# A four-layer transformer step on one core: expert rows fetched in portions, routing with four product banks, ternary comparisons on 32-bit copies

## The chip, the core and the metric

One core of a Trainium2 chip runs the whole program: TensorE (PE, with its weight loads as PEld), VectorE (DVE), ScalarE (ACT), GpSimd (POOL) and SyncE (SP), which issues most transfers. Times are device microseconds of one launch; lower is better. A profiled execution gives one trace; its span runs from its first to its last instruction.

## What is computed

2048 tokens of width 256 (32 sequences of 64) go through four layers, each added to its input after a layer norm:

```python
x = x + _L0_xattn_ref(_layernorm(x), ctx_1024, ...)   # 16 heads of 16
x = x + _L0_ffn_ref(_layernorm(x), ...)               # 8 experts, 2 for each token
x = x + _L1_xattn_ref(_layernorm(x), ctx_1024, ...)   # 16 heads of 128, q and k through an RMS norm
x = x + _L1_ffn_ref(_layernorm(x), ...)               # weights rounded to -1, 0, 1 times a scale of 64
```

The second layer takes, for each token, the two largest of eight gate logits, runs both experts (`silu(g) * u`, inner width 176) and adds their outputs with weights that sum to one. In the third, `q` and `k` are multiplied by the inverse root of their mean square for each head before the scores. The fourth layer's weights are `clip(round(w / scale), -1, 1) * scale`, where `scale` is the mean absolute value of 64 neighbours in bfloat16.

## The kernel before

There are four stages, one for each layer, with a barrier between them. The change touches the second (`experts`) and the third (`attention_wide`). A sum in full precision is split into a high and a low part wherever float32r matmuls are used: ScalarE copies the high part out of PSUM and VectorE subtracts it from the whole for the low one.

**Routing**, the first part of `experts`, works on 16 tiles of 128 tokens in four groups. For each group: `norm` and `norm_apply` on VectorE (L1142, L1147, L1153) with `norm_root` on GpSimd between them (L1341, L1345); `turn_x` and `gate_logits` on TensorE (L930, L940); `choose` on VectorE (L1161 to L1200), which finds the two experts, counts them and works out the shares with an exponential of ScalarE (`gate_odds`, L1069); `rank` on TensorE (L951 to L956); `route` on VectorE (L1206 to L1218), which gives each token its two rows in a scratch tensor in HBM; and `scatter` on GpSimd (L1352), eight indirect transfers for each group. Beside this run the products of value and output weights of the next stage, four heads for each group: TensorE writes one of two banks (L971), ScalarE copies it twice, as high part (L1074) and whole into `staged` (L1077), and GpSimd subtracts (`products_low`, L1358). The order on each engine is written out by hand. On GpSimd it is three `norm_root`, `scatter(0)`, `products_low(0)`, the tables, `norm_root(3)`, then `scatter(g)` and `products_low(g)` for g = 1 to 3. ScalarE has `products_out(g)` ahead of `gate_odds(g + 1)`. SyncE waits for all scatters before it loads the first block.

**Blocks**, the second part, are 39 blocks of 128 sorted rows. In each step r, all engines take one part of some block: `turn_hidden`, `turn_block`, `hidden`, `output` on TensorE (L1030, L1004, L1016, L1043); `gate_up`, `hidden_low`, `block_low` on VectorE (L1282 and L1287, L1293, L1274). Two side jobs are woven in: the first 32 steps split the next stage's weights (ScalarE L136, GpSimd L1414), and from r = 4 on the fourth layer's weights are made ternary in 16 pieces of 128x256, one in two steps. `round_piece` (GpSimd, L1385) rounds a piece to bfloat16; `sum_piece` (VectorE, L1300) sums absolute values over 64; `scale_piece` (GpSimd, L1392, L1396, L1401) makes the scale and two bounds; `compare_piece` (VectorE) compares with four instructions at L1307 and four at L1311; `ternary_piece` (GpSimd, L1407) multiplies by the scale. Rounding and comparing fall in even steps, sum and scale in odd ones.

**Wide attention** has 64 units: 16 tiles by four groups of four heads. `pipeline` gives every engine a list of (lag, function): in step r a function works on unit r minus lag. Its `lead` is how many times eight steps are unrolled ahead of the loop. In each step, ScalarE squares q and k (L1735), VectorE sums the squares (L1788), `root` on GpSimd takes the power -0.5 (L1884, once for q and once for k), and VectorE multiplies (`normalise`, L1804), which empties the PSUM bank for TensorE's next `project` (L1652 for q, L1659 for k). Each tile's first unit also adds the two expert outputs to x (L1824) and takes the layer norm (L1832, L1836, L1893, L1895, L1844). Their rows come by two indirect transfers of GpSimd (`fetch_rows`, L1919) behind copies of their addresses and shares (L1912, L1915). GpSimd's list is

```python
pipeline(pool, UNITS, PER, [(0, fetch), (3, root), (1, split_ctx), (0, layer_norm_root), (5, scale_probs)], 1)
```

so all of `fetch` stands at the head of every fourth step, ahead of `root`, and `scale_probs` (L1877), which waits for VectorE's reciprocal (L1796), at its end.

## Time and profile before

| what | us |
|---|---|
| median of three runs | 1017.6 (1017.17 to 1019.91) |
| the profiled execution | 1018.23 |
| its span | 1016.5 |
| PE busy in the span | 808.0 |
| DVE busy | 667.3 |
| POOL busy | 537.8 |
| ACT busy | 493.1 |

Busy time is a sum over stages with different limits; register and branch instructions and the issue of transfers are not in it. Matmuls are pipelined and their ends are modelled. In a row of the timeline "x6" means six instructions merged, and the bracket is the idle time of the engine before them with what ended it. A row of the stretches gives for each engine the busy us and the number of instructions, then the granted TensorE clock as a share of 2.4 GHz.

### The profile page before, as it was taken

The page shows a single profiled execution, that of the slowest core. Times are in us where ns is not written, and L with a number is a line of the kernel's source. Part 1 is how long each engine was busy: PE and PEld are TensorE (multiplying, and loading weights), DVE is VectorE, ACT ScalarE, POOL GpSimd, SP SyncE. Part 2 cuts the span into 40 slices and gives each one's busy share as a digit, 9 for nine tenths or more (in the row PEclk, how much of TensorE's full clock was granted, in tenths as well). Part 3 has the DMA queues.
Part 4 walks back from the last instruction along what each step waited for, and adds up shares of the span by engine and source line. Part 5 has one row for each costly group of instructions (what it writes and reads, how often), then busy time and mean ns, then how long its engine had stood idle before and what let it go on. Part 6 is the DMA issues. An engine that isn't in the chain of part 4 may idle for free. (4 is left out here: it accounts for less than half of the span.)

```text
span 1016.5 us, 21269 instructions
## 1 busy us (share of the span) xinstructions
PE 808.0 (79%) x5992; PEld 670.9 (66%) x5992; DVE 667.3 (66%) x1650; ACT 493.1 (49%) x1107; POOL 537.8 (53%) x822
## 2 busy tenths in 40 slices
PE   2789998835538889388889898888889988966997
PEld 2567676635427777267777777777777777755886
DVE  4578888634226888267667677767766777625884
ACT  2467777502224554145455554545455555514664
POOL 6589988615653554255454544555545445304664
PEclk9989999855559999689999999999999999968999
DMA  3723433374233233200111101110011111001221
GB/s 113 191 93 141 173 120 147 151 279 181 76 127 111 94 95 90 77 14 22 30 34 39 39 29 39 39 38 26 23 39 39 34 34 46 7 6 51 68 77 52
DMA packets 67035, 78.32 MB, mean 77 GB/s; under 512 B 15131, under 2 KB 59423, under 8 KB 66211
## 3 DMA queue, kind: packets, MB, share of 16 engines
q1 hardware_dynamic: 59282, 51.44, 16.1%
q10 hardware_dynamic: 4624, 17.83, 4.4%
q0 software_dynamic: 3072, 8.39, 2.6%
q8 instruction: 25, 0.41, 0.2%
q14 instruction: 32, 0.25, 0.1%
HBM read 42.11 MB, written 35.52 MB: 76 GB/s over the span
## 5 line engine op out<-in xcount | busy, mean ns | idle before, releaser
L1884 POOL TENSOR_TENSOR w_rnorm<-w_ssq,minus_half 128x4 f32<-128x4 f32 x128 | 128.4, 1014 | 24.9 <-DVE w_ssq L1788 21.9
L1652 PE MATMUL w_q_ps<-w_weights,w_xnt 128*128 128x512 f32 x384 | 107.9, 417 | 25.7 <-DVE w_qn L1804 24.6
L1877 POOL TENSOR_TENSOR w_pn<-w_probs,w_rsums 128x256 f32<-128x256 f32 x64 | 39.2, 613 | 154.7 <-DVE w_rsums L1796 154.7
L1707 PE MATMUL w_o_ps<-w_weights,e_weights 128*128 128x256 f32 x768 | 109.8, 294 | 1.4 <-DVE e_weights L1812 1.4
L1707 PEld LDWEIGHTS w_o_ps<-w_weights,e_weights 128*128 128x128 f32 x768 | 98.2, 195 | 1.7 <-DVE e_weights L1812 1.7
L1652 PEld LDWEIGHTS w_q_ps<-w_weights,w_xnt 128*128 128x128 f32 x384 | 67.9, 190 | 47.2 <-DVE w_qn L1804 28.5
L1788 DVE TENSOR_REDUCE w_ssq<-w_squares 128x4 f32<-128x516 f32 x128 | 84.2, 686 | 22.4 <-ACT w_squares L1735 20.2
L1804 DVE TENSOR_TENSOR w_qn<-w_q_ps,w_rnorm 128x512 f32<-128x512 f32 x64 | 44.3, 692 | 69.8 <-POOL w_rnorm L1884 60.0
L1756 ACT CAST e_weights<-w_y_ps 128x512 fp32r<-128x512 f32 x64 | 37.6, 588 | 97.4 <-PE w_y_ps L1696 97.4
L1812 DVE TENSOR_TENSOR e_weights<-w_y_ps,e_weights 128x512 fp32r<-128x512 f32 x64 | 43.8, 684 | 39.8 <-ACT e_weights L1756 39.1
L679 POOL TENSOR_TENSOR n_kb<-n_kt,n_mask 128x512 f32<-128x512 f32 x64 | 64.8, 1041 | 6.2 <-ACT n_kt L516 6.2
L1735 ACT ACTIVATE w_squares<-w_q_ps 128x512 f32<-128x512 f32 x64 | 38.4, 599 | 43.2 <-PE w_q_ps L1652 42.2
L1659 PE MATMUL w_k_ps<-w_weights,w_cts 128*128 128x512 f32 x192 | 56.3, 402 | 0.0
L1016 PE MATMUL e_wide_ps<-e_weights,e_xbt 128*128 x234 | 50.5, 354 | 3.2 <-issue 1.7
L1669 PE MATMUL w_t_ps<-ident,w_pn 128*128 128x128 f32 x128 | 28.0, 301 | 30.3 <-POOL w_pn L1877 27.5
L670 POOL TENSOR_TENSOR n_pn<-n_probs,n_rsums 128x768 f32<-128x768 f32 (+1 forms) x32 | 39.4, 1251 | 22.8 <-DVE n_rsums L621 22.8
L1696 PE MATMUL w_y_ps<-w_pt,w_cdup 64*128 64x128 f32 x512 | 46.8, 302 | 0.1
L1741 ACT COPY w_pt<-w_t_ps 128x256 f32<-128x256 f32 x64 | 23.8, 372 | 47.2 <-PE w_t_ps L1669 47.2
L1043 PE MATMUL e_o_ps<-e_weights,e_ht 88*128 x234 | 36.7, 292 | 12.0 <-DVE e_ht L1293 11.8
L1804 DVE TENSOR_TENSOR w_kn<-w_k_ps,w_rnorm 128x512 f32<-128x512 f32 x64 | 44.3, 692 | 2.4 <-POOL w_rnorm L1884 1.1
L1016 PEld LDWEIGHTS e_wide_ps<-e_weights,e_xbt 128*128 128x128 f32 x234 | 39.1, 198 | 9.4 <-issue 8.9
L1746 ACT ACTIVATE w_qt<-w_turn_ps,w_gains 128x512 f32<-128x512 f32 x64 | 44.0, 688 | 0.3 <-PE w_turn_ps L1677 0.3
(245 smaller groups left out, 2146.9 us busy)
## 6 DMA issues: line engine op xcount, KB each, us to landing
rows_scratch<-n_zeros ACTq DMA_DIRECT2D x17, 1024.0 KB, 4.5
e_xb<-rows_scratch SPq DMA_DIRECT2D x39, 128.0 KB, 2.1
rows_scratch<-e_yb SPq DMA_DIRECT2D x39, 128.0 KB, 1.7
n_xt<-in_x_dram SPq DMA_DIRECT2D x16, 128.0 KB, 2.3
n_xres<-in_x_dram SPq DMA_DIRECT2D x16, 128.0 KB, 2.1
x_scratch<-n_xres SPq DMA_DIRECT2D x16, 128.0 KB, 1.7
ternary<-x_scratch SPq DMA_DIRECT2D x4, 512.0 KB, 6.1
w_weights_raw<-in_w_wo_dram SPq DMA_DIRECT2D x1, 2048.0 KB
```

The lines of the kernel that those rows point to most:

```text
L670: pool.tensor_tensor(pn[:, :, first:end], probs[:, :, first:end], rsums[:, kind, :, None].to_broadcast([P, HEADS, end - first]), ALU.mult) ...
L679: pool.tensor_tensor(kb[:, u.m % 2, c, b], kt[:, c, None, b * SEQ:(b + 1) * SEQ].to_broadcast([P, HC, SEQ]), mask[:, :, None].to_broadcast ...
L1016: mm = pe.matmul(wide_ps[s % 2][:, 0:GU], xbt[:, s % 2, a, k, :], w1[:, b, bass.ds(expert_of[s], 1), k * GU:(k + 1) * GU].rearrange("p e n ...
L1652: mm = pe.matmul(q_ps[:], xnt[:, a, k, :], wq[:, b, k, cols], start=(a + b + k == 0), stop=(b == 1 and k == DK - 1))
L1659: mm = pe.matmul(k_ps[:], cts[:, s, a, :], wk[:, b, cols], start=(a + b == 0), stop=(b == 1))
L1696: mm = pe.matmul(y_ps[:, par, 0:PAIRS, b * SEQ:(b + 1) * SEQ], cdup[rows, s, b, :], pt[rows, :, b * SEQ:(b + 1) * SEQ], start=True, stop=True)
L1707: mm = pe.matmul(o_ps[:, 0:DIM], y[:, a, h, :], w.product(b, q * QUAD + h), start=(q + h + a + b == 0), stop=(q == NQ - 1 and h == QUAD - ...
L1746: act.activation(qt[:, u.m % 2], turn_ps[:], ACT.Copy, scale=gains[:, 2:3]).then_inc(qt_out, 1)
L1788: dve.tensor_reduce(ssq[:, i, :], squares[:, i], X, ALU.add).then_inc(ssq_made, 1)
L1804: dve.tensor_tensor(out[:, u.m % 2, :].rearrange("p (h d) -> p h d", h=QUAD), ps[:].rearrange("p (h d) -> p h d", h=QUAD), rnorm[:, i, :, ...
L1812: dve.tensor_tensor(y_by_bank(1), y_ps[:, :, 0:PAIRS, :], f32(y_by_bank(0)), ALU.subtract).then_inc(y_lo, 1)
L1884: pool.tensor_tensor(rnorm[:, i, :], ssq[:, i, :], minus_half[:].to_broadcast([P, QUAD]), ALU.pow).then_inc(rnorm_made, 1)
```

## The change

In `attention_wide`, `fetch` goes to the end of GpSimd's list and is cut by unit: the copies in a tile's first step, one transfer in the second and one in the third. All other lags grow by four, on all engines, so the rows are asked for four steps ahead of their use, and `lead` becomes 2. In routing, the products get four banks (the first is also the blocks' `o_ps`); ScalarE copies only the high part and VectorE subtracts straight from PSUM, at set places of its order, so `staged` and GpSimd's `products_low` are gone. The shares and their exponential are worked out once, for all 16 tiles, behind the layout. `gate_logits(2)` and `gate_logits(3)` go ahead of the products. In the ternary pieces, GpSimd copies the rounded values back to 32 bits, VectorE compares with one `tensor_tensor` for each side over 128x256, and GpSimd subtracts the two results before it multiplies.

```diff
-        prod_ps = [bank(f"prod_ps{i}", [P, DIM]) for i in range(2)]
-        o_ps = bank("o_ps", [P, DIM])
+        prod_ps = [bank(f"prod_ps{i}", [P, DIM]) for i in range(4)]
+        o_ps = prod_ps[0]
...
                     for n in range(g * HEADS_EACH, (g + 1) * HEADS_EACH):
-                        if n >= 2:
-                            pe.wait_ge(staged_made, n - 1)
-                        pe.matmul(prod_ps[n % 2][:], following.value(n), following.out(n), start=True,
+                        if n >= 4:
+                            pe.wait_ge(prod_lo, n - 3)
+                        pe.matmul(prod_ps[n % 4][:], following.value(n), following.out(n), start=True,
                                   stop=True).then_inc(prod_made, 1)
...
                 turn_x(2)
+                gate_logits(2)
                 products(0)
-                gate_logits(2)
                 rank(1)
                 turn_x(3)
+                gate_logits(3)
                 products(1)
-                gate_logits(3)
                 rank(2)
...
-                def products_out(g):
+                def products_high(g):
                     for n in range(g * HEADS_EACH, (g + 1) * HEADS_EACH):
                         act.wait_ge(prod_made, n + 1)
-                        act.copy(following.product(0, n), prod_ps[n % 2][:]).then_inc(prod_hi, 1)
-                        if n >= 2:
-                            act.wait_ge(prod_lo, n - 1)
-                        act.copy(staged[:, n % 2, :], prod_ps[n % 2][:]).then_inc(staged_made, 1)
+                        act.copy(following.product(0, n), prod_ps[n % 4][:]).then_inc(prod_hi, 1)
...
+                products_high(2)
+                act.wait_ge(margin_made, GROUPS)
+                act.activation(odds[:], margin[:], ACT.Exp).then_inc(odds_made, 1)
+                products_high(3)
...
+                def products_low(g):
+                    for n in range(g * HEADS_EACH, (g + 1) * HEADS_EACH):
+                        dve.wait_ge(prod_hi, n + 1)
+                        dve.tensor_tensor(following.product(1, n), prod_ps[n % 4][:], f32(following.product(0, n)),
+                                          ALU.subtract).then_inc(prod_lo, 1)
...
                 norm_apply(3)
+                products_low(0)
                 route(1)
                 choose(2)
+                products_low(1)
                 route(2)
                 choose(3)
+                products_low(2)
                 route(3)
                 lay_out()
+                products_low(3)
+                shares()
...
                 def compare_piece(t):
+                    full = [P, NG, ROWGROUP]
...
-                    for n in range(NG):
-                        op = dve.tensor_scalar(above[:, n], rounded[:, t % 2, n], bound[:, 0, n:n + 1], None, ALU.is_gt)
-                    op.then_inc(above_made, 1)
-                    dve.wait_ge(above_made, t + 1)
-                    for n in range(NG):
-                        op = dve.scalar_tensor_tensor(out=sign[:, n], in0=rounded[:, t % 2, n], scalar=bound[:, 1, n:n + 1],
-                                                      in1=above[:, n], op0=ALU.is_lt, op1=ALU.subtract)
-                    op.then_inc(sign_made, 1)
+                    dve.tensor_tensor(above[:], rounded[:, t % 2], bound[:, 0, :, None].to_broadcast(full),
+                                      ALU.is_gt).then_inc(above_made, 1)
+                    dve.tensor_tensor(below[:], rounded[:, t % 2], bound[:, 1, :, None].to_broadcast(full),
+                                      ALU.is_lt).then_inc(below_made, 1)
...
-                    pool.tensor_copy(rounded[:, t % 2].rearrange("p g n -> p (g n)"),
-                                     ternary[:, t * PIECE:(t + 1) * PIECE]).then_inc(rounded_made, 1)
+                    pool.tensor_copy(halved[:].rearrange("p g n -> p (g n)"),
+                                     ternary[:, t * PIECE:(t + 1) * PIECE]).then_inc(halved_made, 1)
+                    pool.wait_ge(halved_made, t + 1)
+                    pool.tensor_copy(rounded[:, t % 2], halved[:]).then_inc(rounded_made, 1)
...
+                    pool.wait_ge(below_made, t + 1)
+                    pool.wait_ge(above_made, t + 1)
+                    pool.tensor_tensor(above[:], above[:], below[:], ALU.subtract).then_inc(sign_made, 1)
                     pool.wait_ge(sign_made, t + 1)
                     pool.tensor_tensor(ternary[:, t * PIECE:(t + 1) * PIECE].rearrange("p (g n) -> p g n", n=ROWGROUP),
-                                       sign[:], scale[:, :, None].to_broadcast(full), ALU.mult).then_inc(ternary_made, 1)
+                                       above[:], scale[:, :, None].to_broadcast(full), ALU.mult).then_inc(ternary_made, 1)
...
-                pipeline(pe, UNITS, PER, [(3, project), (2, turn_x), (4, turn_queries), (5, scores), (6, turn_probs),
-                                          (4, turn_keys), (7, output), (6, mix)], 1)
+                pipeline(pe, UNITS, PER, [(7, project), (6, turn_x), (8, turn_queries), (9, scores), (10, turn_probs),
+                                          (8, turn_keys), (11, output), (10, mix)], 2)
...
+                def fetch(u):
+                    t, s, q = tile_of(u)
+                    if q == 0:
+                        copy_route(t, s)
+                    elif q < 3:
+                        fetch_rows(t, s, q - 1)
...
+                def fetch_rows(t, s, i):
                     pool.wait_ge(slot_out, t + 1)
+                    wait(pool, second_added, t - 1)
                     stand(pool, passed)
-                    for i in range(2):
-                        pool.indirect_dma_start(rows[:, s, i, :], None, ys[:, :],
-                                                bass.IndirectOffsetOnAxis(ap=row_slot[:, s, i:i + 1], axis=0)).then_inc(rows_in[s], 16)
...
-                pipeline(pool, UNITS, PER, [(0, fetch), (3, root), (1, split_ctx), (0, layer_norm_root), (5, scale_probs)], 1)
+                pipeline(pool, UNITS, PER, [(7, root), (5, split_ctx), (4, layer_norm_root), (9, scale_probs), (0, fetch)], 2)
```

## Rows read from the trace of the kernel before

**Rows 1.** The stretch of routing behind its first scatter: PE, PEld, DVE, ACT, POOL, clock.

```profile
247.00:297.00 50.00, 19.16 (x70) 14.04 (x70) 16.25 (x85) 10.55 (x32) 36.40 (x48) 0.53 0.18 66
```

**Rows 2.** Stretches: one whole tile of wide attention, and its part behind the fetch.

```profile
611.28:640.12 28.84, 25.62 (x226) 21.30 (x224) 20.45 (x43) 14.95 (x29) 14.32 (x20) 1.00 0.11 34
611.28:618.15 6.87, 3.88 (x38) 2.93 (x35) 5.34 (x13) 2.78 (x5) 3.46 (x6) 1.00 0.07 20
```

**Rows 3.** Timeline of GpSimd around one fetch, with VectorE's wait behind it.

```profile
637.75 1.11 POOL L1919 DMA_INDIRECT w_rows<-rows_scratch,w_row_slot  x1 [0.67 <-issue]
...
639.17 0.95 POOL L1919 DMA_INDIRECT w_rows<-rows_scratch,w_row_slot  x1 [0.30 <-issue]
...
640.12 2.05 POOL L1884 TENSOR_TENSOR w_rnorm<-w_ssq,minus_half 128x4 f32<-128x4 f32 x2
...
641.31 0.69 DVE L1804 TENSOR_TENSOR w_qn<-w_q_ps,w_rnorm 128x512 f32<-128x512 f32 x1 [3.43 <-POOL w_rnorm L1884]
```

**Rows 4.** Timeline of the last units, which have no fetch, all engines.

```profile
875.07 0.69 DVE L1804 TENSOR_TENSOR w_qn<-w_q_ps,w_rnorm 128x512 f32<-128x512 f32 x1 [0.49 <-POOL w_rnorm L1884]
...
877.21 1.66 PE L1652 MATMUL w_q_ps<-w_weights,w_xnt 128*128 128x512 f32 x6
...
879.32 0.61 POOL L1877 TENSOR_TENSOR w_pn<-w_probs,w_rsums 128x256 f32<-128x256 f32 x1 [3.32 <-DVE w_rsums L1796]
...
880.37 1.98 POOL L1884 TENSOR_TENSOR w_rnorm<-w_ssq,minus_half 128x4 f32<-128x4 f32 x2 [0.43 <-DVE w_ssq L1788]
...
881.41 0.69 DVE L1804 TENSOR_TENSOR w_qn<-w_q_ps,w_rnorm 128x512 f32<-128x512 f32 x1 [0.49 <-POOL w_rnorm L1884]
```

**Rows 5.** Timeline of VectorE's work on a tile's first unit: experts added, layer norm.

```profile
614.38 0.99 DVE L1824 SCALAR_TENSOR_TENSOR w_xt<-w_rows,w_row_share,w_xt 128x256 f32<-128x256 f32 x2
...
615.41 0.43 DVE L1832 BATCH_NORM_STATS2 w_stats<-w_xt 128x6 f32<-128x256 f32 x1
```

**Rows 6.** Timeline of routing: scatters, roots and the waits between.

```profile
237.05 1.25 POOL L1352 DMA_INDIRECT rows_scratch<-ternary,slot  x1 [2.55 <-DVE slot L1218]
...
247.16 2.76 POOL L1358 TENSOR_TENSOR w_weights<-e_staged,w_weights 128x256 fp32r<-128x256 f32 x4
...
249.11 0.84 DVE L1192 TENSOR_SCALAR e_denom<-e_odds 128x4 f32<-128x4 f32 x1 [10.05 <-ACT e_odds L1069]
...
253.45 1.38 DVE L1153 TENSOR_SCALAR ternary<-ternary,e_meanvar,e_rstd 128x256 f32<-128x256 f32 x4 [1.49 <-POOL e_rstd L1345]
...
255.94 1.11 POOL L1352 DMA_INDIRECT rows_scratch<-ternary,slot  x1 [2.53 <-DVE slot L1218]
...
293.37 0.96 POOL L1352 DMA_INDIRECT rows_scratch<-ternary,slot  x1 [0.30 <-issue]
...
296.82 2.59 SPq L901 DMA_DIRECT2D e_xb<-rows_scratch  x3
```

**Rows 7.** Stretches of two blocks each, with and without the weight split beside them.

```profile
346.46:352.15 5.69, 4.86 (x32) 4.25 (x32) 4.95 (x19) 2.97 (x11) 3.12 (x8) 1.00 0.31 91
394.63:399.84 5.21, 4.91 (x34) 4.32 (x33) 4.46 (x18) 2.46 (x8) 1.83 (x6) 1.00 0.33 101
```

**Rows 8.** Timeline of the comparisons, one undisturbed and one beside GpSimd.

```profile
355.61 1.40 DVE L1311 SCALAR_TENSOR_TENSOR e_sign<-e_rounded,e_bound,e_above 128x64 bf16<-128x64 bf16 x4
...
355.80 0.59 POOL L1414 TENSOR_TENSOR w_weights<-w_weights_raw,w_weights 128x192 fp32r<-128x192 f32 x1 [1.72 <-ACT w_weights L136]
...
400.18 0.67 DVE L1307 TENSOR_SCALAR e_above<-e_rounded,e_bound 128x64 bf16<-128x64 bf16 x4
...
400.88 0.87 DVE L1311 SCALAR_TENSOR_TENSOR e_sign<-e_rounded,e_bound,e_above 128x64 bf16<-128x64 bf16 x4
```

**Rows 9.** Groups by line, whole span: the nearest to the new instructions.

```profile
L1274 DVE TENSOR_TENSOR e_xbt<-e_l_ps,e_xbt 128x256 fp32r<-128x256 f32 x39 | 16.3, 419 | 16.9 <-ACT e_xbt L1098 14.5
...
L1358 POOL TENSOR_TENSOR w_weights<-e_staged,w_weights 128x256 fp32r<-128x256 f32 x16 | 11.0, 723 | 0.1
...
L1385 POOL CAST e_rounded<-ternary 128x256 bf16<-128x256 f32 x16 | 6.3, 395 | 0.0
```

More of the change, by code:

```diff
@@ L801, in experts @@
         place = sb("place", [P, GT, 2])
-        margin = sb("margin", [P, GT])
-        odds = sb("odds", [P, GT])
-        denom = sb("denom", [P, GT])
+        margin = sb("margin", [P, TILES])
+        odds = sb("odds", [P, TILES])
+        denom = sb("denom", [P, TILES])
         hit = sb("hit", [P, 2, GT, 2, EXPERTS])
@@ L811, in experts @@
         slot_f = sb("slot_f", [P, GT, 2])
-        staged = sb("staged", [P, 2, DIM])
         counts = sb("counts", [P, EXPERTS])
@@ L843, in experts @@
         bound = sb("bound", [P, 2, NG])
-        above = sb("above", [P, NG, ROWGROUP], BF16)
-        sign = sb("sign", [P, NG, ROWGROUP], BF16)
-        (ternary_in, rounded_made, sums_made, scale_raw_made, scale_made, bound_made, above_made, sign_made,
-         ternary_made) = (sem(n) for n in (
-            "ternary_in", "rounded_made", "sums_made", "scale_raw_made", "scale_made", "bound_made", "above_made",
-            "sign_made", "ternary_made"))
+        above = sb("above", [P, NG, ROWGROUP])
+        below = sb("below", [P, NG, ROWGROUP])
+        (ternary_in, halved_made, rounded_made, sums_made, scale_raw_made, scale_made, bound_made, above_made,
+         below_made, sign_made, ternary_made) = (sem(n) for n in (
+            "ternary_in", "halved_made", "rounded_made", "sums_made", "scale_raw_made", "scale_made", "bound_made",
+            "above_made", "below_made", "sign_made", "ternary_made"))
         x_in_s = [sem(f"x_in_s{g}") for g in range(GROUPS)]
@@ L1156, in choose @@
                 def choose(g):
-                    tiles = slice(g * GT, (g + 1) * GT)
                     dve.wait_ge(logits_made, g + 1)
@@ L1165, in choose @@
                         dve.wait_ge(place_made, g)
+                    tiles = slice(g * GT, (g + 1) * GT)
                     for t in range(GT):
@@ L1170, in choose @@
                         dve.max_index(best_at[:, t, :], best[:, t, :], logits[:, t, :]).then_inc(best_at_made, 1)
-                    if g > 0:
-                        dve.wait_ge(odds_made, g)
-                    dve.tensor_tensor(margin[:], best[:, :, 1], best[:, :, 0], ALU.subtract).then_inc(margin_made, 1)
+                    dve.tensor_tensor(margin[:, tiles], best[:, :, 1], best[:, :, 0], ALU.subtract).then_inc(margin_made, 1)
                     dve.wait_ge(best_at_made, (g + 1) * GT)
@@ L1196, in choose, with shares @@
                     dve.tensor_tensor(seen[:, g + 1, :], seen[:, g, :], added[:], ALU.add).then_inc(seen_made, 1)
-                    dve.wait_ge(denom_made, g + 1)
-                    dve.reciprocal(share[:, tiles, 0], denom[:]).then_inc(share_made, 1)
-                    dve.wait_ge(share_made, 2 * g + 1)
-                    dve.tensor_tensor(share[:, tiles, 1], share[:, tiles, 0], odds[:], ALU.mult).then_inc(share_made, 1)
+                def shares():
+                    dve.wait_ge(odds_made, 1)
+                    dve.tensor_scalar(denom[:], odds[:], 2.0, 2.0, ALU.mult, ALU.add).then_inc(denom_made, 1)
+                    dve.wait_ge(denom_made, 1)
+                    dve.reciprocal(share[:, :, 0], denom[:]).then_inc(share_made, 1)
+                    dve.wait_ge(share_made, 1)
+                    dve.tensor_tensor(share[:, :, 1], share[:, :, 0], odds[:], ALU.mult).then_inc(share_made, 1)
+                def products_low(g):
[3 more added lines that the diff above has]
+                                          ALU.subtract).then_inc(prod_lo, 1)
                 def route(g):
@@ L1353, in scatter @@
                                                     xn[:, t, :], None).then_inc(scattered, 16)
-                def products_low(g):
-                    for n in range(g * HEADS_EACH, (g + 1) * HEADS_EACH):
-                        pool.wait_ge(staged_made, n + 1)
-                        pool.tensor_tensor(following.product(1, n), staged[:, n % 2, :], f32(following.product(0, n)),
-                                           ALU.subtract).then_inc(prod_lo, 1)
                 norm_root(0)
@@ L1364, in _ @@
                 scatter(0)
-                products_low(0)
                 pool.memset(lower[:], 1.0).then_inc(table_made, 1)
@@ L1373, in _ @@
                 scatter(1)
-                products_low(1)
                 scatter(2)
-                products_low(2)
                 scatter(3)
-                products_low(3)
                 def round_piece(t):
@@ L1767, in _ @@
                 act.wait_ge(made, 1)
[L1768 to L1769 removed]
+                pipeline(act, UNITS, PER, [(7, square), (6, x_high), (8, copy_queries), (10, copy_probs),
+                                           (8, copy_keys), (10, y_high), (9, exps)], 2)
             @block.vector
```

60 lines of the change are left out of this document (23 added, 37 removed).

## Prediction

> **What bounds the kernel now.** The chain that ended last stays in the fourth layer, which is not touched, so it says nothing of the two stages in question. I read the waits next, then the timeline of each stage for what ends last there, and the stretches for how busy TensorE is in it.
>
> *Wide attention.* One tile of four units takes 28.84 us, in which TensorE is busy 25.62; nearly all the idle time, 6.87 - 3.88 = 2.99 us, lies in the stretch behind the fetch [rows 2]. The timeline shows why: two indirect transfers of 1.11 and 0.95 us with gaps of 0.67 and 0.30 hold GpSimd until 640.12, `root` starts there, and VectorE has then stood 3.43 us before `qn` [rows 3]. In the last units, where nothing is fetched, that wait is 0.49 us and a unit takes 881.41 - 875.07 = 6.34 us [rows 4]. So three units in four are bound by TensorE and the fourth by GpSimd's transfers. Fourteen units of the trace show the stall: all tiles but the first two, whose fetches fall before the pipeline is full.
>
> *Routing.* From 237.05 to 296.82 GpSimd's queue is what counts: four groups of scatters, each eight times (0.96 + 0.30) = 10.1 us [rows 6]. Between groups it does 2.76 us of subtraction, and VectorE stands 10.05 us for an exponential, because ScalarE has `products_out` ahead of it, that waits for `products_low`, and that stands behind the scatters [rows 6]. TensorE is busy 19.16 of 50 us, at a granted clock of 0.53, near its lower level of 1.2 GHz [rows 1].
>
> *Blocks.* Two blocks take 5.69 us with TensorE busy 4.86 and VectorE 4.95 [rows 7]; in the one with the comparisons VectorE has no gap. Without GpSimd's weight split beside them two take 5.21 us.
>
> **The change, part by part.**
>
> *Fetch.* GpSimd's step now ends with `scale_probs` and then the copies, one transfer, another transfer, or nothing. In the steady unit `scale_probs` ends at 879.32 + 0.61 = 879.93 and `root` starts at 880.37 [rows 4]. A transfer after 879.93 with a gap of 0.30 to 0.67 and 0.95 to 1.11 of its own [rows 3] ends at 881.18 to 881.71: `root` is 0.8 to 1.3 us late, in two steps of four. What can take that up is the distance from the end of `qn` to TensorE's use of the bank: `qn` ends at 875.07 + 0.69 = 875.76, `project` starts at 877.21 [rows 4], 1.45 us later, since TensorE has other units' work until then. So each portion is hidden by TensorE, narrowly, and TensorE's time then brings VectorE back in step for the next unit. The copies (under 0.4 us) fall in a tile's first step. There VectorE also has 0.99 + 0.43 us and more of expert sums and layer norm [rows 5], which so far ran under the stall. They come ahead of `y_low` and the sums of squares. VectorE is busy 20.45 us in a tile [rows 2], so in four units of 6.34 it would idle 4.9, or 1.2 in each; of 1.6 us of extra work and 0.4 of copies 0.8 is left, by which `qn` comes late, again under 1.45. With all of it hidden a tile takes TensorE's busy time, 25.6 us [rows 2] (four times 6.34 are 25.4, and x is turned once). I take 25.8, which saves 3.0 us, and 14 tiles give **42 us**. The bounds are nothing hidden (below, as the slower rival) and 28.84 - 25.62 = 3.2 times 14, 45. The transfers are asked for four units ahead, so nobody waits for their landing. The longer lags add steps in which only GpSimd works on the first fetch, as it does now; the first sum waits for the same transfers, and `lead` 2 changes no order. Both cost nothing. SyncE's queue is unchanged.
>
> *Routing.* GpSimd's queue becomes scatter 0, tables, `norm_root(3)`, then scatters 1 to 3. Group 0 starts 0.4 us sooner (the shares no longer stand in VectorE's first `choose`) and ends at 246.8. The tables, five small instructions, take some 0.9 us and the root the 1.49 that VectorE waits for it now [rows 6]: 249.2. VectorE then applies the norm, 1.38 us, and subtracts four products at 0.42 or less each [rows 9], 1.6 us; from there to the scatter are the 255.94 - 254.83 = 1.1 us of `route` [rows 6]. Scatter 1 starts at about 253.4 in place of 255.94 and ends at 263.5. For slot 2, TensorE at its low clock has `turn_x(3)`, `gate_logits(3)`, four products and `rank(2)` behind the norm, for which I put 11.5 us from 250.6 on: the least sure number, out of the 19.16 us that this and two more groups of products and ranks take now [rows 1]. With 1.1 us of `route` that is 263.2, just in time. Slot 3 is early. So scatters 2 and 3 follow without a gap and the last ends at about 284.1; the first block load comes 2.5 us behind it, as now (293.37 + 0.96 to 296.82), at 286.6. That is **10 us** sooner. Bounds: 12.5 if scatter 1 starts when the root is done, 8 if slot 2 is 2 us late. Shares and last products run beside 20 us of scatters: nothing.
>
> *Comparisons.* On VectorE 0.67 + 0.87 us [rows 8] give way to two instructions over 128x256 with two inputs in SBUF. No row has one; the nearest is L1274, the same size out of PSUM, 0.42 us [rows 9]. Two make 0.84: 0.7 us less in 16 of 39 blocks. GpSimd gets a copy of 128x256, as the cast's 0.40, and a subtraction, 0.72 or less [rows 9], for each piece: its 3.12 us in two blocks [rows 7] become 4.2, and with the gaps of its dependent steps about 4.7. TensorE's floor is 4.86 to 4.91 [rows 7]. If only that bound, thirteen pairs would save 5.69 - 4.9 = 0.8 each and three more 0.3, 11 us. But VectorE's L1311 took 1.40 us in place of 0.87 where GpSimd's L1414 of 0.59 fell inside it: 0.53 more, almost all of that instruction [rows 8]. GpSimd's 4.7 and the comparisons' 0.84 that must keep apart make up to 5.5. I take the middle, 5.25, for 0.45 times 13 and 1 for the rest: **7 us**, between 0 and 11.
>
> By the Trainium skill, SBUF — State Buffer, the section on what contends, a VectorE instruction with two SBUF inputs and a GpSimd instruction that reads SBUF lock each other out for their whole length. The trace agrees, with those 0.53 of 0.59 us. By that rule alone the pair would be 5.5 and this part worth 3.5 us; by TensorE's floor alone, 11.
>
> The sum is 42 + 10 + 7 = 59 us. The profiled execution took 1018.23 us, 1.7 over its span and 0.6 over the median; I subtract from the median, 1017.6 - 59 = 958.6, say 959.
>
> **Rivals.**
>
> 1. *The cover is too thin.* In a tile's first unit the expert sums, or in the next two the portions, come later than 1.45 us, so TensorE stops after all. For it: the margin is 1.45 against up to 1.35, and in the first unit 0.8 us is left of a sum of rough terms. Against: a unit with a portion has none of that work. Half of the stall returning, 1.5 us for each of 14 tiles, gives back 21: 980 us.
> 2. *GpSimd sets the pace of the blocks.* VectorE's comparison waits for GpSimd's bounds, and GpSimd for the comparison. If the pair comes to 5.7 to 6.2 us the part gives nothing, or loses 6 in thirteen pairs: 966 to 972 us. For it: 4.7 + 0.84 is near. Against: GpSimd waits for VectorE's results anyway, so the two need not meet.
> 3. *Slower.* The place is GpSimd's tail in the tile's first three steps; the price, `root` late by 0.4 us in one and by 1.35 in two, plus VectorE's extra 1.6, 4.7 us for a tile, if `project` follows `qn` at once. Against the 3.0 of now this is 1.7 more in 14 tiles, 24 us, less the 17 of the other parts: 1017.6 + 24 - 17 = 1025 us. It decides from the point where under 0.5 us of the 1.45 is left, since then a tile loses more than the 3.0 + 17 / 14 = 4.2 us that are to be had. Nothing in rows 3 and 4 speaks for it.
> 4. *Routing gains nothing*, as slot 1 still waits behind the root and slot 2 behind TensorE at half clock: 969 us. Against: the 2.76 us between the groups go in any case.
>
> **How the numbers follow.** The forecast has 0.60; rival 1 has 0.17, rival 2 0.15, rival 4 0.04, the slower one 0.03 and the rest 0.01. The low end takes the bounds of gain, 45 + 12.5 + 11 = 68.5, and 2 more: 947. The high end takes in rivals 2 and 4 and rival 1: 982. A measurement of this kernel tells about 0.3% from no change, 3 us. Only the slower rival, and a rare one between, reach that: faster 0.95, same 0.02, slower 0.03.
>
> **What would show it.** In the tile of wide attention: 25.6 to 26 us, TensorE without idle time, VectorE's wait before `qn` under 1 us, L1919's successor in steps of one transfer behind `scale_probs`. A tile of over 27 is rival 1. In routing: first block load at 286 to 288, one gap between scatters 0 and 1, none later. In blocks: pairs of 4.9 to 5.5; comparisons longer than 0.45 us each show the lock. The forecast is wrong if the units with a portion take over 7 us.

## The result, and the profile after

The changed kernel takes 959.16 us (median of 4 runs, 957.16 to 961.11) beside 1017.97 us of the kernel before on the same chip: a ratio of 0.9419, with a 95% interval of 0.939 to 0.9449. The forecast was 959.0 us, the range 947 to 982. The profiled execution took 957.16 us, with a span of 955.5.

To see where the time went I cut both traces at the same marks: the first load of the router's x, the first load of a block's rows, the copy that ends the last block, the first fetch of wide attention, its last output, and the first statistics of the fourth layer. The lengths between the marks, in us:

| stage | before | after | difference |
|---|---|---|---|
| start to the router's first load | 213.74 | 213.07 | -0.67 |
| routing | 83.08 | 71.97 | -11.11 |
| blocks | 119.63 | 108.78 | -10.85 |
| wide attention | 485.15 | 445.31 | -39.84 |
| to the fourth layer's statistics | 11.81 | 13.65 | +1.84 |

These make 60.6 of the 61.0 us between the spans. 1.84 are given back because VectorE waits 4.22 us for the fourth layer's first load in place of 2.35: from issue to landing that load took 3.92 us in place of 2.05.

**Wide attention.** The stretch of one tile (length, then busy us of PE, PEld, DVE, ACT and POOL with the number of instructions, the granted clock, the share of time in which the DMA engines were busy, and GB/s), against 28.84 before [rows 2]:

```profile
616.65:642.71 26.06, 25.51 (x223) 21.31 (x224) 20.32 (x44) 15.03 (x30) 14.38 (x20) 1.00 0.12 34
```

TensorE now idles 0.55 us in this tile. GpSimd's timeline of the step that holds the first transfer, and when VectorE goes on:

```profile
618.65 0.61 POOL L1871 TENSOR_TENSOR w_pn<-w_probs,w_rsums 128x256 f32<-128x256 f32 x1 [2.63 <-DVE w_rsums L1790]
619.43 1.05 POOL L1922 DMA_INDIRECT w_rows<-rows_scratch,w_row_slot  x1 [0.16 <-issue]
620.51 2.03 POOL L1878 TENSOR_TENSOR w_rnorm<-w_ssq,minus_half 128x4 f32<-128x4 f32 x2
...
621.67 0.69 DVE L1798 TENSOR_TENSOR w_qn<-w_q_ps,w_rnorm 128x512 f32<-128x512 f32 x1 [1.35 <-POOL w_rnorm L1878]
```

Behind `scale_probs` stands one transfer, then at once the root. `qn` waits 1.35 us where it waited 3.43 [rows 3]. TensorE's side is in the groups by line, whose last part is the idle time ahead of the group and what ended it; the first two are of the kernel before, the other two of the one after:

```profile
L1652 PE MATMUL w_q_ps<-w_weights,w_xnt 128*128 128x512 f32 x384 | 107.9, 417 | 25.7 <-DVE w_qn L1804 24.6 <-DVE w_xnt L1852 1.0
L1669 PE MATMUL w_t_ps<-ident,w_pn 128*128 128x128 f32 x128 | 28.0, 301 | 30.3 <-POOL w_pn L1877 27.5 <-DVE w_xnt L1852 1.8
```

```profile
L1646 PE MATMUL w_q_ps<-w_weights,w_xnt 128*128 128x512 f32 x384 | 109.9, 423 | 4.6 <-DVE w_qn L1798 3.6 <-DVE w_xnt L1846 1.0
L1663 PE MATMUL w_t_ps<-ident,w_pn 128*128 128x128 f32 x128 | 27.8, 298 | 12.9 <-POOL w_pn L1871 9.9 <-DVE w_xnt L1846 1.8 <-issue 0.2
```

Two groups hold the whole stall: 25.7 + 30.3 - 4.6 - 12.9 = 38.5 of the 39.84 us. The fetch at the head of GpSimd's step had held up not only the root but also the probabilities behind it (`turn_probs`, `w_t_ps`).

**Routing.** In the timeline, GpSimd's root, then VectorE's chain to slot 1, the first scatter that waits for it, the third group's first scatter, the last scatter, and SyncE's first block load:

```profile
247.41 1.05 POOL L1342 TENSOR_TENSOR e_rstd<-e_vareps,minus_half 128x4 f32<-128x4 f32 x1
248.49 1.38 DVE L1144 TENSOR_SCALAR ternary<-ternary,e_meanvar,e_rstd 128x256 f32<-128x256 f32 x4 [8.59 <-POOL e_rstd L1342]
...
252.31 1.10 POOL L1349 DMA_INDIRECT rows_scratch<-ternary,slot  x1 [3.85 <-DVE slot L1213]
...
262.57 0.96 POOL L1349 DMA_INDIRECT rows_scratch<-ternary,slot  x1 [0.30 <-DVE slot L1213]
...
281.58 0.96 POOL L1349 DMA_INDIRECT rows_scratch<-ternary,slot  x1 [0.30 <-issue]
...
285.04 1.48 SPq L901 DMA_DIRECT2D e_xb<-rows_scratch  x2
```

One gap of 3.85 us is left, between scatters 0 and 1; slot 2 comes just in time, as the bracket of 0.30 at 262.57 shows (that is the usual distance), and the rest runs through. VectorE's 10.05 us for the exponential and the subtractions between the groups [rows 6] are gone.

**Blocks.** The pairs alternate between two forms. VectorE and GpSimd around the comparisons of two neighbouring pairs:

```profile
343.18 0.43 DVE L1307 TENSOR_TENSOR e_above<-e_rounded,e_bound 128x256 f32<-128x256 f32 x1
343.52 0.42 DVE L1309 TENSOR_TENSOR e_below<-e_rounded,e_bound 128x256 f32<-128x256 f32 x1
...
344.00 0.60 POOL L1408 TENSOR_TENSOR w_weights<-w_weights_raw,w_weights 128x192 fp32r<-128x192 f32 x1 [0.86 <-DVE e_below L1309]
...
348.50 0.42 DVE L1307 TENSOR_TENSOR e_above<-e_rounded,e_bound 128x256 f32<-128x256 f32 x1 [0.62 <-POOL e_bound L1392]
348.70 0.67 POOL L1408 TENSOR_TENSOR w_weights<-w_weights_raw,w_weights 128x192 fp32r<-128x192 f32 x1 [0.24 <-ACT w_weights L136]
348.84 0.82 DVE L1309 TENSOR_TENSOR e_below<-e_rounded,e_bound 128x256 f32<-128x256 f32 x1
349.32 0.59 POOL L1374 CAST e_halved<-ternary 128x256 bf16<-128x256 f32 x1
```

In the first, the comparisons take 0.43 and 0.42 us, and GpSimd works only behind them. In the second, GpSimd's bounds come 0.62 us late, its weight split falls onto `below`, and that takes 0.82; the cast behind takes 0.59 where it has 0.40 alone. The stretches, a pair each:

```profile
340.22:345.24 5.02, 4.57 (x32) 4.29 (x32) 3.94 (x12) 2.66 (x10) 3.77 (x10) 1.00 0.34 108
345.24:350.53 5.29, 4.87 (x34) 4.28 (x32) 4.18 (x12) 3.21 (x12) 4.66 (x12) 1.00 0.31 99
```

Four blocks take 10.31 us, 5.15 for a pair, where it was 5.69 [rows 7]. How this splits depends on the marks: from one output copy of ScalarE (L1113) to the next but one, the pairs are some 4.7 and 5.5 us in turn.

### The profile page after: what moved, and what is told of

It reads as the page before. It is cut to its first block and busy times, and to the rows that moved or that the text cites. A ratio compares the mean times of both kernels' runs of the same rounds, so it can differ in the third digit from the quotient of the medians.

```text
span 955.5 us, 21138 instructions
## 1 busy us (share of the span) xinstructions
PE 797.4 (83%) x5992; PEld 667.0 (70%) x5992; DVE 655.0 (69%) x1561; ACT 489.3 (51%) x1088; POOL 547.5 (57%) x838
## 5 line engine op out<-in xcount | busy, mean ns | idle before, releaser
L1646 PE MATMUL w_q_ps<-w_weights,w_xnt 128*128 128x512 f32 x384 | 109.9, 423 | 4.6 <-DVE w_qn L1798 3.6
L1016 PE MATMUL e_wide_ps<-e_weights,e_xbt 128*128 x234 | 49.9, 350 | 3.1 <-issue 1.5
L670 POOL TENSOR_TENSOR n_pn<-n_probs,n_rsums 128x768 f32<-128x768 f32 (+1 forms) x32 | 38.8, 1233 | 21.9 <-DVE n_rsums L621 21.9
L1634 PE MATMUL w_s_ps<-w_kt,w_qt 128*64 128x64 f32 x1024 | 43.9, 228 | 0.0
L1653 PEld LDWEIGHTS w_k_ps<-w_weights,w_cts 128*128 128x128 f32 x192 | 37.2, 194 | 9.2
L1634 PEld LDWEIGHTS w_s_ps<-w_kt,w_qt 128*64 128x64 f32 x1024 | 35.0, 137 | 10.6 <-issue 10.5
```

The lines of the kernel that those rows point to most:

```text
L1016: mm = pe.matmul(wide_ps[s % 2][:, 0:GU], xbt[:, s % 2, a, k, :], w1[:, b, bass.ds(expert_of[s], 1), k * GU:(k + 1) * GU].rearrange("p e n ...
L1634: mm = pe.matmul(s_ps[half, h, :], qt[:, u.m % 2, h, half], kt[:, u.m % 2, h, half], start=True, stop=True)
L1646: mm = pe.matmul(q_ps[:], xnt[:, a, k, :], wq[:, b, k, cols], start=(a + b + k == 0), stop=(b == 1 and k == DK - 1))
L1653: mm = pe.matmul(k_ps[:], cts[:, s, a, :], wk[:, b, cols], start=(a + b == 0), stop=(b == 1))
```

## The experiments

**1 to 3: each part alone**, in the kernel before. The three edits are the three parts of the diff: fetch and lags, the router, the ternary pieces.

> The kernel before with only the wide attention's edits: portions, lags longer by four, lead 2. By the reading so far this edit is worth 40 us of the 61 that the two profiles differ by, so about 978 us. If the three edits lean on one another (a rival: the earlier end of the blocks lets the wide stage start with other transfers out of the way), it gives under 36.

> The kernel before with only the routing edits. The first block's load came 11.1 us sooner in its stage; nothing behind it changes, so about 1007 us. The rival, that the blocks' end is set by the next stage's weights and not by their start, gives no change: 1018.

> The kernel before with only the ternary edits. The blocks took 10.85 us less in the profile of the changed kernel, of which the pairs of blocks explain 0.6 us for each of 13 and the rest the first blocks; about 1009 us if the pairs alone are this edit's, 1007 if all of it is. A rival, GpSimd as the bound of the blocks, would leave 1016 or more.

| kernel | us | ratio to before (95%) | its stage, us |
|---|---|---|---|
| fetch alone | 982.49 | 0.9647 (0.9596 to 0.9699) | wide 445.28 |
| routing alone | 1008.44 | 0.9884 (0.9854 to 0.9914) | routing 70.96 |
| ternary alone | 1011.39 | 0.9912 (0.9877 to 0.9947) | blocks 110.57 |

The parts take off 3.5, 1.2 and 0.9%, in all 5.6% beside the 5.8% of the whole. Each acts in its own stage and leaves the other two as they were, to about 2 us: wide 487.13 and 486.95 without the fetch's part, against 485.15 before. So the gains add. The rivals of all three expectations fall. What is given back ahead of the fourth layer (11.81 us before, 13.65 after) comes with the routing part alone (13.48), and not with the fetch (11.49) or the ternary part (11.72); but experiment 9 has the routing part too, and 11.97. Why that one load lands later in some profiles stays open.

**4: all portions in one.** In the kernel after:

```diff
-                    elif q < 3:
-                        fetch_rows(t, s, q - 1)
+                        for i in range(2):
+                            fetch_rows(t, s, i)
```

> The changed kernel with copies and both transfers in one step again, in the step of the expert sums, but still four units ahead. If it is the cutting into portions that pays (the end of one step is the head of the next in GpSimd's queue), the root is 2.8 us late and the sums add 0.8, against 1.45 that TensorE covers: 2 us for each of 14 tiles, about 987 us. If the earlier fetch or its place pays, it stays at 959.

It takes 1004.38 us (ratio 0.984, 0.9805 to 0.9875), 17 more than was expected if cutting is what pays. The wide stage is 490.87 us, longer even than before. So the earlier request and the place behind `scale_probs` are worth little by themselves: TensorE's two groups stand idle for 49.9 us in all below, against 56.0 in the kernel before. The end of one step and the head of the next are the same place in GpSimd's queue, apart from what stands between them. The size needs a second cause. GpSimd's rows of one fetch, VectorE's `qn` behind it, and TensorE's two groups:

```profile
719.73 1.10 POOL L1922 DMA_INDIRECT w_rows<-rows_scratch,w_row_slot  x1 [0.76 <-issue]
...
721.14 0.95 POOL L1922 DMA_INDIRECT w_rows<-rows_scratch,w_row_slot  x1 [0.30 <-issue]
...
722.10 2.03 POOL L1878 TENSOR_TENSOR w_rnorm<-w_ssq,minus_half 128x4 f32<-128x4 f32 x2
...
723.29 0.69 DVE L1798 TENSOR_TENSOR w_qn<-w_q_ps,w_rnorm 128x512 f32<-128x512 f32 x1 [4.02 <-POOL w_rnorm L1878]
```

```profile
L1646 PE MATMUL w_q_ps<-w_weights,w_xnt 128*128 128x512 f32 x384 | 114.4, 437 | 37.8 <-DVE w_qn L1798 36.8 <-DVE w_xnt L1846 1.0
L1663 PE MATMUL w_t_ps<-ident,w_pn 128*128 128x128 f32 x128 | 28.0, 301 | 12.1 <-POOL w_pn L1871 9.8 <-DVE w_xnt L1846 2.0
```

The idle time is 32.4 us more than in the kernel after, and the stage is 45.6 longer. The rest is in the clock. Stretches of 2 us behind the fetch of another tile:

```profile
692.00:694.00 2.00, 0.10 (x2) 0.00 (x0) 0.36 (x1) 0.58 (x1) 1.99 (x3) 1.00 0.48 140
694.00:696.00 2.00, 1.61 (x7) 1.29 (x7) 2.00 (x6) 0.33 (x1) 1.20 (x3) 0.94 0.52 172
696.00:698.00 2.00, 2.00 (x8) 1.60 (x7) 1.76 (x4) 1.18 (x3) 0.64 (x2) 0.50 0.23 52
698.00:700.00 2.00, 2.00 (x25) 1.60 (x24) 1.58 (x4) 1.10 (x4) 1.46 (x2) 0.71 0.36 112
700.00:702.00 2.00, 2.00 (x20) 1.87 (x20) 1.40 (x4) 0.94 (x2) 0.53 (x1) 1.00 0.00 0
```

TensorE does nearly nothing for 2 us, and soon after it is granted half its clock (1.2 in place of 2.4 GHz) for 2 us and more. This happens eight times in the stage, in its second half in every other tile. There the unit with the fetch takes 10.35 us, and in the tiles between, where the clock stays at 1.00, 9.20. TensorE's busy time over 490 us of this stage is 429.2 us, against 416.1 over the 445 of the kernel after: 13.1 us more for the same matmuls. 32.4 + 13.1 = 45.5, which is the 45.6. The kernel before stood 3.0 us in each tile and kept its clock [rows 2], in two pieces of 1.5 us at two places, where here it stands 2.3 us in one. That it is the single longer piece which costs the clock is argued from this one contrast.

**5: two transfers in one portion, without the copies.** In the kernel after:

```diff
-                    elif q < 3:
-                        fetch_rows(t, s, q - 1)
+                    elif q == 1:
+                        for i in range(2):
+                            fetch_rows(t, s, i)
```

> Both transfers of a tile stand behind the scaling of the second unit, the copies stay where the change has them. Theory (the portion between two roots must be shorter than the 1.45 us by which TensorE's supply of normalised queries covers a root): this portion holds two transfers, about 2.2 to 2.4 us, so that one root of each tile comes 0.75 to 1.1 us too late, and the tile takes 26.8 to 27.2 us instead of 26.06: 970 to 977 us, more if the granted clock falls beside the longer idle stretch as it did with everything in one portion (then up to 990). Rival (what matters is the place, four units ahead of its use, and only the sum of all in one portion was too much): 957 to 963 us. Both expect routing and block stages as in the kernel after (72.0 and 108.8 us).

It takes 973.66 us (965.07 to 977.36; ratio 0.9543, 0.9477 to 0.9609). The wide stage is 454.52 us, 9.2 more than after. The tile is 26.59 us on average of two, under the expected 26.8 to 27.2. The step and TensorE's group:

```profile
646.81 0.61 POOL L1871 TENSOR_TENSOR w_pn<-w_probs,w_rsums 128x256 f32<-128x256 f32 x1 [2.13 <-DVE w_rsums L1790]
...
647.71 1.11 POOL L1923 DMA_INDIRECT w_rows<-rows_scratch,w_row_slot  x1 [0.28 <-issue]
...
649.12 0.95 POOL L1923 DMA_INDIRECT w_rows<-rows_scratch,w_row_slot  x1 [0.30 <-PE w_t_ps L1663]
...
650.09 2.04 POOL L1878 TENSOR_TENSOR w_rnorm<-w_ssq,minus_half 128x4 f32<-128x4 f32 x2
...
651.26 0.69 DVE L1798 TENSOR_TENSOR w_qn<-w_q_ps,w_rnorm 128x512 f32<-128x512 f32 x1 [2.33 <-POOL w_rnorm L1878]
```

```profile
L1646 PE MATMUL w_q_ps<-w_weights,w_xnt 128*128 128x512 f32 x384 | 108.4, 418 | 14.2 <-DVE w_qn L1798 13.2 <-DVE w_xnt L1846 1.0
```

Two transfers overrun the cover, by 14.2 - 4.6 = 9.6 us in 16 tiles, and that is the stage's 9.2. The clock stays at 1.00. The root starts 2.67 us behind the end of `scale_probs`, in place of 0.44 in the steady unit [rows 4]: 2.2 us late, of which 0.6 reach TensorE. So the cover is some 1.6 us here, near the 1.45 of the prediction. The cost rises in steps with the portion: one transfer costs nothing that shows, two cost 0.6 us a tile, two with the copies in the unit with VectorE's extra work 2.8, the clock's share included. The other 5 us of this kernel's median lie elsewhere: in its profile in the start (215.50) and in the blocks (111.95), of whose spread experiment 11 tells. So the median lies in the expected 970 to 977 us in part by luck.

**6: the transfer ahead of `scale_probs`**, where GpSimd waits for the sums anyway.

```diff
-                pipeline(pool, UNITS, PER, [(7, root), (5, split_ctx), (4, layer_norm_root), (9, scale_probs), (0, fetch)], 2)
+                pipeline(pool, UNITS, PER, [(7, root), (5, split_ctx), (4, layer_norm_root), (0, fetch), (9, scale_probs)], 2)
```

> A portion of the fetch stands ahead of the scaling of the probabilities in GpSimd's unit, where GpSimd waits 2.1 to 3 us for their sums, and no longer between the scaling and the next root. Theory: the two units of a tile whose root now comes late (6.60 and 6.76 us beside 6.30 and 6.39) fall to the length of the others if lateness of the root is what lengthens them: tile 25.4 to 25.7 us instead of 26.06, the wide stage 5 to 9 us shorter, 950 to 955 us. Rival 1 (these two units are longer by their own work on TensorE, the projection and the transposes of a tile): no difference, 957 to 961 us. Rival 2 (a transfer issued there delays the scaling, and with it the context of the tile before): 961 to 968 us.

It takes 961.09 us (959.33 to 962.53; ratio 0.9437, 0.9402 to 0.9472), wide stage 444.35. The waits for the root go as meant: over 600 to 720 us of the trace `qn` waits for it 4.4 us in place of 14.2. The tile stays at 26.02 us and its long units at 6.6 to 6.8. So my theory fell and rival 1 holds: those units are longer by TensorE's own work, and the 1.35 us for which `qn` waits in the kernel after cost nothing. With one transfer the cover holds.

**7: comparisons in bfloat16.** In the kernel after, `rounded`, `above` and `below` are bfloat16 and GpSimd's second copy is gone:

```diff
-                    pool.tensor_copy(halved[:].rearrange("p g n -> p (g n)"),
-                                     ternary[:, t * PIECE:(t + 1) * PIECE]).then_inc(halved_made, 1)
-                    pool.wait_ge(halved_made, t + 1)
-                    pool.tensor_copy(rounded[:, t % 2], halved[:]).then_inc(rounded_made, 1)
+                    pool.tensor_copy(rounded[:, t % 2].rearrange("p g n -> p (g n)"),
+                                     ternary[:, t * PIECE:(t + 1) * PIECE]).then_inc(rounded_made, 1)
```

> The comparisons stay two tensor-tensor operations, but on a bfloat16 copy with bfloat16 results, so that GpSimd makes one copy of a chunk and not two. Theory 1 (in the longer of two alternating pairs VectorE waits for GpSimd's bounds, and GpSimd is the later one of the two): GpSimd has 0.4 us less for each chunk, a pair falls from 5.15 to some 4.9 us, and the block stage from 108.8 to 103 to 106 us: 954 to 957 us. Theory 2 (the 32-bit copy is what keeps the two engines off each other's port): on bfloat16 the comparison takes the port together with GpSimd's copies, a pair takes 5.2 to 5.6 us, the block stage 109 to 117 us: 959 to 967 us. Theory 3 (TensorE with 4.9 of 5.15 us sets the pair): stage 105 to 109 us whatever GpSimd does. Other stages as in the kernel after.

It takes 956.16 us (954.54 to 957.04; ratio 0.938, 0.9344 to 0.9415), and the block stage 104.90. Its stretch, and two of its groups between 320 and 365 us:

```profile
330.00:360.00 30.00, 29.83 (x205) 27.26 (x204) 25.06 (x69) 18.78 (x64) 23.12 (x58) 1.00 0.37 112
```

```profile
L1306 DVE TENSOR_TENSOR e_above<-e_rounded,e_bound 128x256 bf16<-128x256 bf16 x9 | 3.8, 426 | 0.6
L1308 DVE TENSOR_TENSOR e_below<-e_rounded,e_bound 128x256 bf16<-128x256 bf16 x9 | 3.8, 419 | 0.0
```

TensorE is busy 29.83 of 30 us: the pair, now some 4.75 us, has reached TensorE's own time. Theory 1 holds, theory 2 falls, and so does theory 3's premise that TensorE needs 4.9 us for a pair. The 3.9 us by which the stage is shorter than 108.78 are read at like clocks, with no fall in either profile (experiment 11). So the 32-bit copy was a cost, and what the change gained in this part comes from the rest of it: two instructions over 128x256 in place of eight over 128x64, with the subtraction moved to GpSimd. These two were not run apart. The comparisons take 0.42 us in either type, where they don't meet GpSimd. By the Trainium skill, VectorE: DVE Perf Modes, the section on what auto-detection checks, a `tensor_tensor` takes two elements at a time only in mode 2×_1P, where every tensor is 16-bit; the bounds are 32-bit here, and the trace agrees with its 426 and 419 ns.

**8: the router's last root in the midst of the first scatters.** The tables go ahead of them, and `scatter` gets a first and a last tile.

```diff
                 norm_root(2)
-                scatter(0)
...
+                scatter(0, 0, 2)
                 norm_root(3)
+                scatter(0, 2, GT)
```

> The root of the last normalisation of the router stands between the two halves of the first tile's scatters, not behind all of them. Theory (what now comes last for the first scatter of routing slots is this root, then the chain of VectorE behind it): the root ends 4 to 5 us earlier, the first slot scatter starts at 248 to 250 us instead of 252.31 when the routing of the first tiles is ready too, and the last of GpSimd's unbroken row of scatters ends as much earlier: routing stage 67.5 to 69.5 us instead of 71.97, 954.5 to 957 us. Rival (the row is bound by the scatters themselves, which are as many and whose start moves by as much as they are late elsewhere): the stage stays 71.5 to 72.5 us, 958 to 961 us. Fetch and blocks as in the kernel after.

It takes 957.32 us (955.2 to 958.92; ratio 0.9395, 0.9358 to 0.9433). The root ends at 243.30 in place of 248.46, the scatters run without a gap from 243.49 on, and the routing stage is 67.66 us, 4.3 less, as the theory had it: the rival falls. In this profile the blocks took 111.87 us, 3.1 more, so that most of it doesn't show in the span; the median of 957.32 lies between the two expected ranges.

**9: the three edits together** (6, 7 and 8).

> Three of the single edits together: the comparisons on a bfloat16 copy, the router's last root between two halves of the first scatters, and the portion of the fetch ahead of the scaling of the probabilities. Theory (the stages stand one behind the other and each edit acts in its own): the routing stage loses 4.3 us and the blocks 3.9 against the kernel after, as in the profiles of the single edits, the wide stage at most 1 us: routing about 67.7, blocks 104.9 where TensorE's granted clock rises once at their start and 3 us more where it falls back for a while, wide 444.5; about 950 us. Rival (an edit that moves the start of the blocks also moves what collides there, so that the gains don't add): 953 to 957 us.

It takes 949.73 us (948.42 to 952.57; ratio 0.931, 0.9272 to 0.9348), against 958.99 of the kernel after on the same chip: 1% less, and faster than both kernels. Routing takes 67.52 us, the blocks 106.48 with the clock falling back once, wide attention 446.26.

**10: two product banks.** In the kernel after, `n % 4` becomes `n % 2`, and TensorE waits for `prod_lo, n - 1`.

> The kernel after with two product banks in place of four. Theory 1 (the four banks only let a group's four products run in one go; what the routing gained came from GpSimd and ScalarE no longer standing between the scatters): TensorE's third product of a group waits for VectorE's subtraction, which stands behind the norm, so that the ranking of slot 1 comes about 2 us later and the row of scatters with it: routing stage 73 to 75 us instead of 72.0, 960 to 963 us. Theory 2 (the banks are what uncouples the groups): slot 2 is late too, since its ranking stands behind products that wait for subtractions behind the next norm or route; more than 4 us in all, routing stage 76 to 80 us, 963 to 968 us. Blocks and wide stage as in the kernel after.

It takes 966.79 us (963.88 to 967.5; ratio 0.9472, 0.9431 to 0.9513), the routing stage 76.31, 4.3 more. VectorE's timeline ahead of slot 1:

```profile
253.82 0.75 DVE L1194 TENSOR_TENSOR w_weights<-e_prod_ps,w_weights 128x256 fp32r<-128x256 f32 x2
255.96 0.42 DVE L1194 TENSOR_TENSOR w_weights<-e_prod_ps,w_weights 128x256 fp32r<-128x256 f32 x1 [1.39 <-ACT w_weights L1070]
256.81 0.42 DVE L1194 TENSOR_TENSOR w_weights<-e_prod_ps,w_weights 128x256 fp32r<-128x256 f32 x1 [0.43 <-ACT w_weights L1070]
258.34 0.19 DVE L1201 TENSOR_TENSOR e_at<-e_r_ps,e_bases 128x32 f32<-128x32 f32 x1 [1.10 <-PE e_r_ps L956]
```

Half of the products wait for a bank until the norm is applied; VectorE stands 1.39 + 0.43 us for the second half and 1.10 more for the ranking that TensorE has behind them. Slot 1 comes 3.9 us later (42.7 behind the stage's start in place of 38.8), slot 2 is 0.3 us late, slot 3 in time. Of the 4.3 us, 0.7 lie ahead of the first scatter, where the banks play no part: from the first scatter to the last it is 49.1 us in place of 45.5, so the banks are worth 3.6 of the routing part's 11.1. The place is theory 1's, the totals are those that theory 2 expected (76 to 80, 963 to 968), and the size lies between the two. The other 7.5 us were not split further among the subtractions, the exponential and the order of the gate logits. Of the median's 7.8 us over the kernel after, 3 more lie in this profile's start (216.38 in place of 213.43); what moved that stage, which no edit touches, stays open.

**11: the kernel after again.**

> The kernel after, unchanged, beside the others on this chip. All theories: 957 to 961 us, ratio 0.942. Of the block stage: in the kernels with the same comparisons it took 108.8 us where the granted clock rose once at its start, and 111.8 to 112.0 us where it rose, fell back and rose again; if that is chance of the execution and not of the edits, this kernel can show either, and no other value.

It takes 958.99 us (957.42 to 961.08; ratio 0.94, 0.9361 to 0.9439), and its block stage 112.30 us in place of 108.78, with no edit at all. Stretches of 3 us at the start of its blocks:

```profile
290.00:293.00 3.00, 3.00 (x15) 2.79 (x13) 1.01 (x3) 1.30 (x5) 0.59 (x1) 0.62 1.02 429
293.00:296.00 3.00, 0.69 (x4) 0.20 (x2) 1.01 (x3) 0.80 (x3) 0.59 (x1) 0.94 0.61 229
296.00:299.00 3.00, 2.67 (x11) 2.68 (x11) 0.59 (x2) 0.88 (x3) 0.00 (x0) 0.50 0.16 44
299.00:302.00 3.00, 3.00 (x14) 2.98 (x14) 1.36 (x4) 0.96 (x4) 0.59 (x1) 0.50 0.08 27
302.00:305.00 3.00, 3.00 (x23) 2.88 (x22) 1.55 (x5) 1.85 (x7) 0.59 (x1) 0.92 0.23 68
```

The same start in the first profile of this kernel:

```profile
291.00:294.00 3.00, 3.00 (x13) 2.83 (x12) 1.01 (x3) 1.00 (x4) 0.60 (x1) 0.50 1.03 431
294.00:297.00 3.00, 1.34 (x7) 0.68 (x6) 1.38 (x4) 1.20 (x4) 0.59 (x1) 0.83 0.47 169
297.00:300.00 3.00, 3.00 (x23) 2.90 (x22) 1.36 (x5) 1.47 (x5) 0.59 (x1) 1.00 0.14 44
```

And in the kernel before:

```profile
306.00:310.00 4.00, 2.20 (x13) 1.68 (x12) 1.43 (x4) 1.31 (x6) 0.59 (x1) 0.93 0.47 160
310.00:314.00 4.00, 4.00 (x22) 3.98 (x21) 1.71 (x5) 1.79 (x7) 0.59 (x1) 0.59 0.12 38
```

TensorE's short idle stretch behind the first blocks is followed by 6 us at half clock in the one, by none in the other, and by some 3 in the kernel before. The profiles with 32-bit comparisons sort by that: 108.78 us with no fall, 110.57 and 111.10 (experiments 3 and 10) with the shorter one, 111.76 to 112.30 with the longer one (5, 6, 8 and this one); in experiment 4, with 111.89, the clock rose late instead. That the stage would show one of two values and no other is not so: experiment 10 has a third. So a difference of up to 3.5 us between two profiles of this stage says nothing of an edit, and what the ternary part gains is read at like clocks: 119.63 before against 110.57 and 111.10, with the short fall in all, is 8.5 to 9.1 us; 121.31 in experiment 1 against the 112.30 here, with the long one in both, is 9.0. The medians of experiment 3 differ by 8.5 us, which agrees. The routing stage, too, is 70.92 us here in place of 71.97, and that 1 us lies ahead of its first scatter.

## Why the prediction was right

**Fetch, 42 us predicted, 39.8 measured.** The mechanism holds: the stall was GpSimd's transfers ahead of the root, a portion of one is covered, and TensorE's own time then sets the tile. The tile was to be 25.8 us; tiles of 26.05 and 25.90 alternate, 25.98 on average against 28.81 before, and 14 times 2.83 are 39.6. The miss is that four units of TensorE's are not 6.34 us each but 6.30 to 6.77, with next to no idle time. One sign was set wrong: VectorE's wait before `qn` was to be under 1 us and is 1.35 in the unit shown, and experiment 6 shows that this costs nothing. Rival 1 was the right mechanism to fear: experiment 5 has it with one transfer more. Its price of 1.5 us a tile was too high for that step and too low for all in one portion, as it left the clock out.

**Routing, 10 predicted, 11.1 measured.** Behind the stage's start, which came 0.7 us sooner, scatter 1 was to start at 253.4, hence 252.7, and did at 252.31; slot 2 was to be just in time, and its scatter stands at 0.30 us behind the one before. The last scatter was to end at 284.1, and did at 282.54. Against the second profile of the kernel after the part is 12.2, the difference lying ahead of the first scatter. Experiment 10 shows what the prediction had not priced: without the four banks 3.6 of the 11.1 us go.

**Comparisons, 7 predicted, 8.5 to 9.1 measured at like clocks.** The 10.85 us between the two profiles shown hold some 2 of the clock's: it fell back at the start of the blocks in the kernel before and not in the one after (experiment 11). The steady pair was put at 5.25 us, the middle between TensorE's floor and the lock, and is 5.15. But counted by the output copies no pair stands in the middle: the pairs alternate, in one the lock shows as forecast (0.82 us for `below`), behind bounds that come 0.62 us late, in the other it doesn't show at all. That the average came out near the middle is luck in part. The prediction read the lock of the Trainium skill, SBUF — State Buffer, the section on who interferes with whom, as 5.5 us for every pair; the trace bears the lock out where the two engines meet, and they meet in every other pair. TensorE's floor was put at 4.86 to 4.91 us; experiment 7 ran at about 4.75, so it was 0.1 too high.

**Not foreseen:** 1.8 us given back ahead of the fourth layer, and the clock at the start of the blocks, which moves that stage by up to 3.5 us with no edit. The sum of 59 us stands beside 58.8 between the medians, by terms that miss by -2.2, +1.1 and +1.5 to +2.1, less the 1.8. Where each gain lies and what makes it was foreseen; that the sum comes so near is luck in part, as the misses cancel.

## What to carry to other kernels

Work that one engine does for later can stand anywhere in its queue, but only in pieces shorter than what the engine behind it has in hand: measure that cover (here 1.45 us) and cut the work to it. Cutting paid twice here, as the long stall also cost TensorE its clock, so look at the granted clock behind every idle stretch before a wait is priced by its length alone. Where a copy serves only a type, try the change without it: here the copy was a loss. And compare two profiles of a stage only where the granted clock took the same course in both.

## What was not expected of the hardware

- In experiment 4 the granted clock fell to 0.50 behind a stretch of 2 us with TensorE busy 0.10, in about every other tile; the same stall in the tiles between (2.00 us with TensorE busy 0.00) left it at 1.00. It cost 13.1 us of TensorE's time in the stage. By the Trainium skill, TensorE: Matmul & The Clock Gate, the part on the clock gate, the throttled clock is the default and activity releases it; the trace agrees so far as the clock rose again while TensorE worked through.
- The same kernel, run twice, had its block stage at 108.78 and at 112.30 us, and the clock fell back once more behind its first rise in the second alone.
- VectorE's comparison of 128x256 took 0.42 to 0.43 us in 32-bit and in bfloat16 alike, and 0.82 beside GpSimd's weight split.
